# A vision tower with a mixture of experts: first biases folded into the routed experts' first weights

## What was changed

The normalised features of a token sum to zero. So row 0 of each routed expert's first weights is subtracted from all its rows, which leaves the product as it was and frees row 0; the bias is written there, and the stored tokens have 1 as feature 0. The rows 0 of all experts are loaded, negated by VectorE, stored to `less_dram`, and added to the weights in SBUF by 15 DMAs of GpSimd's queue with `accum_op`; when all have landed, one DMA of the sync queue writes the biases. The bias matmuls, their selectors and the splitting go, and ScalarE scales the second weights of experts 7 to 14. The rest of the diff is declarations and semaphores merged or renamed.

```diff
@@ -387,6 +380,10 @@
         def expert_here(eng, e):
 
             eng.wait_ge(ld_w[e // 2 % (EARLY // 2)], 32 * (e // EARLY) + (16 if e == E - 1 else 32))
+
+        def all_scaled(eng):
+            eng.wait_ge(scaled, FC * (NS + E - len(MULT_ACT)))
+            eng.wait_ge(scaled_a, FC * len(MULT_ACT))
 
         def rows_written(eng):
 
...
@@ -438,6 +434,11 @@
 
             for e in range(EARLY):
                 load_expert(e)
+
+
+            sp.dma_start(less[:, :], experts.rearrange("(e p) n -> p e n", p=P)[0, :, 0:2 * F]).then_inc(ld_less, 16)
+            sp.wait_ge(less_done, 1)
+            sp.dma_start(less_dram, less[:, :]).then_inc(st_less, 16)
             sp.wait_ge(ct_mm, PAIRS)
             for e in range(EARLY, E):
                 load_expert(e)
...
@@ -454,6 +455,11 @@
             sp.wait_ge(xr_out, 3)
             sp.dma_start(x_dram[(TT - 1) * P:T, :], rows_st[0:LAST, TT - 1]).then_inc(st_x, 16)
 
+
+            sp.wait_ge(added, 16 * E)
+            sp.dma_start(wres[0:1, :].rearrange("p (e n) -> p e n", e=E)[:, :, 0:2 * F],
+                         bias1.rearrange("(o e) n -> o e n", o=1)).then_inc(ld_rte, 16)
+
             sp.wait_ge(comb_done, 2)
             for q in range(4):
                 rows = comb_dram.rearrange("e (t q c) -> e t q c", q=4, c=32)[:, :, q, :]
...
@@ -546,6 +552,15 @@
                 expert_here(pool, e)
                 times_mult(wres[:, e * WC + W1C:(e + 1) * WC], mult[:, e * FC:(e + 1) * FC])
 
+            def less_first(e):
+
+                expert_here(pool, e)
+                if e == 0:
+                    pool.wait_ge(st_less, 16)
+                nc.gpsimd.dma_start(
+                    wres[:, e * WC:e * WC + W1C].rearrange("p (c n) -> p c n", c=DC),
+                    less_dram[e:e + 1, :].unsqueeze(1).to_broadcast([P, DC, 2 * F]), accum_op=ALU.add).then_inc(added, 16)
+
             def sums(n):
                 pool.wait_ge(op_done, DC * (n + 1))
                 pool.tensor_tensor(half(hs, n), xc[:, n], half(h1, n), ALU.add).then_inc(sum_done, 1)
...
@@ -561,30 +576,20 @@
                 nc.gpsimd.tensor_tensor(sq[:, 0, c], h1[:, c, 0:HT], h1[:, c, 0:HT], ALU.mult).then_inc(ln2.sq, 1)
             sums(0)
             shared_mult(1)
-            pool.wait_ge(ld_rte, 48)
+            pool.wait_ge(ld_rte, 32)
             pool.tensor_copy(tri_bf[:, :], rte[:, C_TRI:C_TRI + P]).then_inc(tri_done, 1)
+
+            pool.wait_ge(ln2.out, DC)
+            for e in range(0, 6):
+                less_first(e)
             sums(1)
-
             pool.wait_ge(ln2.rs, 2)
-            for e in range(NMULT):
-                expert_mult(e)
+            for e in range(6, 11):
+                less_first(e)
             pool.wait_ge(ln3.rs, 1)
-            pool.tensor_copy(bias_t[:, :], bias_f[:, :]).then_inc(bias_step, 1)
-            pool.wait_ge(bias_step, 1)
-            pool.tensor_tensor(bias_r, bias_f[:, :], bias_t[:, :], ALU.subtract).then_inc(bias_step, 1)
-            pool.wait_ge(bias_step, 2)
-            pool.tensor_copy(bias_t[64:96, :], bias_r[64:96, :]).then_inc(bias_step, 1)
-            pool.wait_ge(bias_step, 3)
-            pool.tensor_copy(bias_t[32:64, :], bias_r[32:64, :]).then_inc(bias_done, 1)
-            pool.wait_ge(bias_done, 1)
-            pool.tensor_tensor(bias_f[64:96, :], bias_r[64:96, :], bias_t[64:96, :], ALU.subtract).then_inc(bias_step, 1)
-            pool.wait_ge(bias_step, 4)
-            pool.tensor_copy(bias_t[64:96, :], bias_f[64:96, :]).then_inc(bias_done, 1)
-            pool.wait_ge(bias_done, 2)
-            pool.tensor_scalar(sel[:, NCOPY:NT, 1], rte[:, C_TILE:C_TILE + E].unsqueeze(2).to_broadcast([P, E, TM]),
-                               rte[:, C_SELROW:C_SELROW + 1], None, ALU.is_equal).then_inc(sel_base, 1)
-
-            for e in range(NMULT, E):
+            for e in range(11, E):
+                less_first(e)
+            for e in range(E - len(MULT_ACT)):
                 expert_mult(e)
 
             def gather(i):
...
@@ -754,8 +759,18 @@
                 act.wait_ge(xr_mm, r + 1)
                 n = 2 if r < 2 else 1
                 rows = P if r < 2 else LAST
-                nc.scalar.activation(rows_st[0:rows, 2 * r:2 * r + n].rearrange("p t d -> p (t d)"),
-                                     ps[0:rows, 2, 0:n * D], ACT.Copy).then_inc(xr_out, 1)
+
+                nc.scalar.activation(rows_st[0:rows, 2 * r:2 * r + n, 0], ones_bf[0:rows, 0:n], ACT.Copy)
+                nc.scalar.activation(rows_st[0:rows, 2 * r:2 * r + n, 1:D],
+                                     ps[0:rows, 2, 0:n * D].rearrange("p (t d) -> p t d", t=n)[:, :, 1:D],
+                                     ACT.Copy).then_inc(xr_out, 1)
+
+            def expert_mult(e):
+                expert_here(act, e)
+                for f in range(FC):
+                    at = e * WC + W1C + f * D
+                    nc.scalar.activation(wres[:, at:at + D], wres[:, at:at + D], ACT.Copy,
+                                         scale=mult[:, e * FC + f:e * FC + f + 1]).then_inc(scaled_a, 1)
 
             def unit(k, u, e, n):
                 j = u % 2
...
@@ -766,6 +781,11 @@
                                      bias=stage[:, e, WC + j:WC + j + 1]).then_inc(gel_done, 1)
                 if k in (1, 2, 3):
                     rows_out(k - 1)
+                if 3 <= k < 7:
+                    if k == 3:
+                        act.wait_ge(ld_rte, 32)
+                    for e in MULT_ACT[2 * k - 6:2 * k - 4]:
+                        expert_mult(e)
 
             shared_units(unit)
             act.wait_ge(gt, 2)
...
@@ -1020,6 +1040,9 @@
             def turn(p, par, ahead):
                 if ahead >= 3:
                     key_block(p + 3, 1 - par)
+                if p == PAIRS - 3:
+                    dve.wait_ge(ld_less, 16)
+                    nc.vector.tensor_scalar(less[:, :], less[:, :], -1.0, None, ALU.mult).then_inc(less_done, 1)
                 if ahead == 1:
                     attention_out(0, (0,))
                 if p >= 1:
...
@@ -1264,14 +1284,6 @@
                 dve.wait_ge(tab_out, 5)
                 nc.vector.tensor_tensor(dest_i[:, :], tab[:, 0], rte[:, C_DUMP:C_DUMP + NT],
                                         ALU.max).then_inc(idx_done, 1)
-
-            def selectors():
-                dve.wait_ge(sel_base, 1)
-                dve.wait_ge(own_done, 2)
-                for level, at, lo, hi in ((0, 0, 0, NT), (1, 0, NT, NOVER)):
-                    nc.vector.tensor_scalar(sel[:, at:at + hi - lo, level],
-                                            owner_f[:, lo:hi].unsqueeze(2).to_broadcast([P, hi - lo, TM]),
-                                            rte[:, C_SELROW:C_SELROW + 1], None, ALU.is_equal).then_inc(sel_over, 1)
 
             def routing(k):
                 if k == 1:
...
@@ -1291,7 +1303,6 @@
                     owners()
                     tables()
                     softmax_start()
-                    selectors()
 
             def unit(k, u, e, n):
                 j = u % 2
...
@@ -1769,19 +1780,15 @@
                 if i >= 2:
                     pe.wait_ge(a_done, i - 1)
                 if i == 0:
-                    pe.wait_ge(bias_done, 2)
-                    pe.wait_ge(sel_base, 1)
-                    pe.wait_ge(sel_over, 2)
-                    pe.wait_ge(scaled, FC * (NS + E))
+                    pe.wait_ge(ld_rte, 48)
+                    all_scaled(pe)
                 if i == E:
                     pe.wait_ge(ld_copy, 32 * NCOPY)
                 if i == 0:
                     pe.wait_ge(idx_done, 1)
-                for half_rows, level in ((slice(0, TM), 0), (slice(TM, P), 1)):
-                    mm(ps[half_rows, 4 + i % 2, :], sel[0:BIAS_ROWS, column(i), level], bias_t[:, :], True, False)
                 for c in range(DC):
                     for rows, weights in weights_1(i, c):
-                        last = mm(ps[rows, 4 + i % 2, :], xT[:, i % 2, c, rows], weights, False, c == DC - 1)
+                        last = mm(ps[rows, 4 + i % 2, :], xT[:, i % 2, c, rows], weights, c == 0, c == DC - 1)
                 last.then_inc(f1_mm, 1)
 
             def gated_transposed(i):
...
@@ -1914,19 +1921,15 @@
         weights(e) + [columns(b1[e][F:]), columns(b1[e][:F]), columns(mult[e])], axis=1) for e in range(NS)], axis=1)
     arrays["experts"] = np.concatenate([np.concatenate(weights(e), axis=1) for e in range(NS, NE)])
     arrays["mults"] = np.concatenate([columns(mult[e]) for e in range(NS, NE)], axis=1)
-    bias1 = np.zeros((BIAS_ROWS, 2 * F), f32)
-    for q in range(3):
-        bias1[32 * q:32 * q + E] = b1[NS:]
-    arrays["bias1"] = bias1
+    arrays["bias1"] = b1[NS:]
     e_, q_ = np.arange(E), np.arange(TOPK * TT)
     token = (q_ % TT)[None, :] * P + p
-    selrow = np.where((p % 32 < E) & (p < BIAS_ROWS), p % 32, -1)
     arrays["rtes"] = np.concatenate([
```

(55 more changed lines are left out.)

## The computation

```python
h = _layernorm(h + _L0_attn_ref(h, ...), axis=-1)      # no scale, no offset: features sum to zero
h = _layernorm(h + _L0_ffn_ref(h, ...), axis=-1)

# in _L0_ffn_ref
h = jnp.einsum('td,efd->etf', xt, fc1_w) + fc1_b[:, None, :]
xh, g = (h[..., :F], h[..., F:])
a = jax.nn.gelu(g, approximate=False) * xh * geglu_mult[:, None, :]
yexp = jnp.einsum('etf,edf->etd', a, fc2_w) + fc2_b[:, None, :]
y = jnp.einsum('etd,te->td', yexp, comb)
```

## Where the time went without the edit

| | |
|---|---|
| median of 3 runs | 224.33 us (224.29 to 229.33) |
| the profiled execution, its time | 225.24 us |
| its span | 223.4 us |
| TensorE matmuls busy | 211.3 us, 95% |
| weight loads busy | 136.6 us, 61% |
| VectorE busy | 100.8 us, 45% |
| ScalarE busy | 90.4 us, 40% |
| GpSimd busy | 110.4 us, 49% |
| chain that ended last | TensorE 85%, VectorE 6%, DMA 3% |

### Its profile

How to read it: one execution, slowest core, us unless ns; L and a number is a source line. 1 busy time by engine, 2 the same in 40 slices (tenths; PEclk the granted TensorE clock), 3 DMA queues, 4 the chain that set the end, 5 groups by cost and what they waited for, 6 DMA issues and landing times.

```text
span 223.4 us, 4408 instructions
## 1 busy us (share of the span) xinstructions
PE 211.3 (95%) x1585; PEld 136.6 (61%) x1585; DVE 100.8 (45%) x288; ACT 90.4 (40%) x211; POOL 110.4 (49%) x145
## 2 busy tenths in 40 slices
PE   7999899999998999999999998998999999998992
PEld 4776577678786666767776733444544455455681
DVE  4075562848854252554799824422202222230044
ACT  2003634578867343445311621343343444334023
POOL 0040007269797039479999774134566551156000
PEclk9999999999999999999999999999999999999799
DMA  6999999300000697000200133179753120112733
GB/s 227 403 393 384 368 427 422 125 4 3 1 4 3 240 427 319 3 0 3 95 15 0 45 98 95 32 309 327 256 208 106 60 88 23 48 50 104 221 119 108
DMA packets 11648, 34.44 MB, mean 154 GB/s; under 512 B 2426, under 2 KB 4139, under 8 KB 11628
## 3 DMA queue, kind: packets, MB, share of 16 engines
q1 hardware_dynamic: 9612, 28.66, 33.8%
q0 software_dynamic: 2016, 5.51, 8.2%
HBM read 25.43 MB, written 4.01 MB: 132 GB/s over the span
## 4 chain that ended last, share of the span: by engine, by line
PE 85%; DVE 6%; DMA 3%; issue 2%; ACT 2%; another core or an unknown queue 1%; POOL 1%; ACTq 0%; DVEq 0%
PE ps L362 75%; PE ps L1750 2%; PE ps L1561 2%; PE ps L1574 2%; PE ps L1794 2%; DMA embed_sb<-embed 2%; DMA embed_sb<-x_dram,gather_i 1%; PE ps L1494 1%; DVE embed_sb L1229 1%; DVE ln_mem L938 1%; POOL embed_sb L593 1%; DVE ln_rs L906 1%; PE ps L1665 1%; DVE embed_sb L1047 0%
## 5 line engine op out<-in xcount | busy, mean ns | idle before, releaser
L362 PE MATMUL ps<-wres,cT 128*64 (+1 forms) x360 | 65.9, 468 | 0.6 <-DVE cT L1329 0.6
L362 PEld LDWEIGHTS ps<-wres,cT 128*64 128x64 f32 (+1 forms) x360 | 25.8, 131 | 25.8 <-issue 17.9
L602 POOL DMA_INDIRECT y_dram<-ln_mem,dest_i x21 | 20.6, 982 | 31.8 <-ACT ln_mem L792 28.1
L538 POOL TENSOR_SCALAR wres<-wres,mult 128x256 f32<-128x256 f32 x30 | 29.1, 988 | 3.7 <-DVE ln_rs L929 3.7
L1322 DVE TENSOR_TENSOR h<-ps,h 128x256 f32<-128x256 f32 x21 | 8.2, 420 | 46.0 <-PE ps L1794 21.8
L593 POOL DMA_INDIRECT embed_sb<-x_dram,gather_i x21 | 20.6, 979 | 9.1 <-issue 5.5
L370 POOL TENSOR_TENSOR wres<-wres,cst_sb 128x148 f32<-128x148 f32 x16 | 10.3, 665 | 23.1 <-DVE wres L960 19.7
L786 ACT ACTIVATE h<-ps 128x256 f32<-128x256 f32 x21 | 7.9, 383 | 30.2 <-PE ps L362 22.7
L362 PE MATMUL ps<-h,stage 128*128 128x296 f32 x64 | 18.0, 419 | 0.0
L792 ACT ACTIVATE ln_mem<-ps 128x256 f32<-128x256 f32 x21 | 8.0, 385 | 14.9 <-PE ps L362 13.3
L362 PEld LDWEIGHTS ps<-h,stage 128*128 128x128 f32 x64 | 11.7, 190 | 3.7 <-issue 0.4
(11 more groups left out here) (216 smaller groups left out, 375.2 us busy)
## 6 DMA issues: line engine op xcount, KB each, us to landing
wres<-experts SPq DMA_DIRECT2D x15, 768.0 KB, 13.1
embed_sb<-embed SPq DMA_DIRECT2D x6, 416.0 KB, 5.3
wres<-ut SPq DMA_DIRECT2D x3, 768.0 KB, 8.9
stage<-shared SPq DMA_DIRECT2D x2, 771.0 KB, 12.9
wres<-y_dram SPq DMA_DIRECT2D x4, 384.0 KB, 4.4
stage<-wres SPq DMA_DIRECT2D x2, 512.0 KB
f1v<-fc_v SPq DMA_DIRECT2D x1, 512.0 KB
f2u<-fc_u SPq DMA_DIRECT2D x1, 512.0 KB
```

The costliest lines, as they stand in the source:

```text
L362: return nc.tensor.matmul(o, w, x, start=start, stop=stop)
L538: pool.tensor_scalar(w[:, f * D:(f + 1) * D], w[:, f * D:(f + 1) * D], factors[:, f:f + 1], None, ALU.mult).then_inc(scaled, 1)
L602: pool.indirect_dma_start(out=y_dram[:, :], out_offset=bass.IndirectOffsetOnAxis(ap=dest_i[:, column(i):column(i) + 1], axis=0), in_=ys[:, ...
```

## On the chip

Change in run time: +1.6%.

| | before | after |
|---|---|---|
| median | 224.31 us | 228.89 us |
| lowest to highest, 10 runs each | 223.21 to 229.33 us | 226.48 to 232.19 us |
| the profiled execution, its time and span | 225.24 and 223.4 us | 231.24 and 229.4 us |

The ratio is 1.0165, 95% interval 1.0108 to 1.0222: slower, where 218.0 us had been predicted.

A forecast was written before the change was run, and what follows sets the result against it. TensorE was taken to bound the kernel: 224.3 us less 7.1 us of bias matmuls, plus 0.8 us for waits on scatters and gathers, gave 218.0 us, range 216 to 223 us.

The forecast's parts named there:

- What bounds the kernel: Routed tiles: TensorE bounds the kernel, the chain of waits being almost only matmuls, 5.75 us per pair beside transposes.
- The bias matmuls' price: Routed tiles: four bias matmuls per pair cost 0.68 us, 7.1 us over ten and a half pairs; upper bound 8.3 us.
- the sum: Whole kernel: 224.3 us less 7.1 us for bias matmuls, plus 0.8 us for waits on scatters and gathers.
- The adds' DMA time: GpSimd's queue: 15 adding DMAs, 7.9 MB, 26 us at the queue's earlier rate, doubled to 52 us for reading two operands.
- That the adds fit, behind matmuls, before the first routed tile needs them: Before the routed tiles: adds may start soon after 71 us, first routed tile's matmuls at 135 us, so 52 us fit.
- The prediction's slow case: First routed tile: it waits for adds ending at about 150 us, kernel about 235 us; slower by over 2%: 0.12.
- GpSimd and ScalarE: Before the gathers: GpSimd's 15 issues take 17 us, its scaling ends no later than 123.8 us; mostly idle ScalarE takes sixteen scalings.
- The way to a slower kernel: First routed tile waits because adds run at a third of plain rate or GpSimd's issues stall; slower by over 2%: 0.12.

## Looking back

### Why the prediction was wrong

The main cause of the slower time: the 15 adding DMAs kept the 16 DMA engines full until 131.6 us, which is 2 us past the moment at which the first routed tile had started before (129.5 us), and the load of the biases had to wait for the last of them and took 3.9 us more. The tiles started 6.0 us late, and in both profiles of the changed kernel the first pair ran at half clock behind the wait. With the adds turned into plain writes of the same size and number the kernel took 0.9815 of the time before; with each add covering half of its bytes 0.9877; with the adds left out 0.9774; as changed 1.0165. With the adds kept and only the biases' load left out it was 0.9971. Each ratio is against the kernel before on the same chip. So of the 3.9% between the kernel as changed and the one without adds about half, 1.9%, hangs on that small load behind the last add, and the other half on the adds themselves.

- **What bounds the kernel: right.** The prediction named TensorE; the routed tiles after are the same back-to-back matmuls, 5.31 us of them in a steady pair.
- **The bias matmuls' price: mis-sized.** The prediction took 0.68 us in each pair of tiles, 7.1 us in all; a steady pair lost 0.44 us (5.75 to 5.31), times 10.5 is 4.6 us. What it had wrong is the first layer's price as twice the second's, 3.38 us: alone it takes 3.65 us. 4.06 us with the bias matmuls less 3.65 us without is 0.41 us. Their busy time on the page, 8.3 us, was further off. With the adds left out, the whole change took 4.6 us off the kernel (221.00 against 225.57 us), where the sum had 6.3.
- **The adds' DMA time: right, on the high side.** The estimate was 52 us of all engines. They raised their queue's share of the span from 8.2% of 223.4 us to 26.7% of 229.4 us, but both hold the 18.3 us of gathers and scatters, so the adds took about 43 us: 61.3 - 18.3, or 183 GB/s. The plain writes took 39.5 - 18.3 = 21.2 us, 371 GB/s. Byte for byte an add cost twice a write, as assumed, and not because its packets were smaller: at the same 2 KB an adding packet took 178 ns and a plain one of the sync queue 84 ns. The Trainium skill, "Collectives: The Full Stack", "The bandwidth ceiling: the fold count and why AG ≠ RS ≠ AR", says of collectives in a ring that the reducing one gets half the rate of the copying one, since its add reads two sources; the ratio here agrees, the reason no run here shows.
- **That the adds fit, behind matmuls, before the first routed tile needs them: this step failed, in three places.** First, the deadline. The prediction took 135 us for the first routed tile's matmuls. That was the second pair of tiles; the first ran its first layers from 129.5 us, ahead of the stretch from which the prediction's row was taken. Second, the engines were not free. From about 74.5 to 131.6 us there are 57 us; the adds' 43 us share them with the seven late experts' loads, 5.5 MB, 12.9 us at the 427 GB/s that the loads reach. 43 + 12.9 = 56 us: full, and all but the adds' rate could be read from the profile before. Third, the hop at the end. The bias load can only be issued when the last add has landed, and took 3.9 us; with it, the adds would have had to be done by 125.6 us. Without that load the kernel took 0.9971 of the time before, the adds being as late as ever.
- **What a late start costs: left out.** The prediction's slow case had the wait alone. In the profile of the changed kernel TensorE's granted clock fell to 0.50 at the end of the wait, and the first pair took 6.53 us instead of the 3.58 us that it took at clock 1.00 without the bias load. So 6.0 us of lateness at the first pair were 7.8 us at the second, though the bias matmuls were gone.
- **GpSimd and ScalarE: right.** The prediction had 15 issues at 1.1 us, 17 us, and no later end of the scalings. It was 18.7 us, and GpSimd's scalings ended at 115.4 us, ScalarE's at 123.9 us, both ahead of the gathers' landing at 131.0 us. The first add issues seem to have cost a little: from 80 to 90 us TensorE was busy for 8.59 us against 9.70 before and with the cheaper plain writes, and the gathers were issued 0.5 us later.
- **The way to a slower kernel** had been named: the first tile waits for the adds. It was given with 150 us as the adds' end and 235 us as the time, at a third of the plain rate. The mechanism happened at half the plain rate, with the end at 131.6 us; the chance for slower was too small, for the case needed no slow DMAs, only a deadline read right.

The Trainium skill, "DMA: Bandwidth & Descriptors", "Rules for kernel authors", says that DMAs of SP, ACT and GpSimd all run on the same 16 engines and that spreading them brings no bandwidth. The trace agrees: from 90 to 100 us, with loads and adds in flight, the share was 1.07 and the rate 316 GB/s, between the 418 GB/s of loads with plain writes and the 207 GB/s of adds alone.

What stays open: how much of the loss a kept clock would have given back. Fill matmuls in the wait did not keep it (1.0143 against 1.0121 for the changed kernel on the same chip), so that was not tested. Nor is it shown that the first pair ran at the low clock in every execution: the two profiles of the changed kernel are of executions of 231.24 and 229.96 us. The mean granted clocks of the executions of 226 to 229 us, 0.970 to 0.985, speak for it, as the profile of 229.96 us with its slow first pair has 0.985.

### What to carry to other kernels

When work moves from a compute engine to the DMA queues, write down the deadline of the first consumer from a trace window that begins ahead of it, and fill the stretch up to it with everything that the 16 DMA engines carry: the new transfers at their own rate, the old ones, and any small load that can only be issued behind the last. A gain on the path of 4.6 us here was worth less than a stretch that was full to 2 us past its deadline, with a load of 3.9 us behind it. An add in place of a write doubled a transfer's DMA time here, so price it from plain transfers of the same bytes times two.

### What the runs showed of the hardware

- Adding DMAs from HBM into SBUF (packets of 2 KB, one source row broadcast to 128 partitions) ran at 207 GB/s with hardly anything else in flight, 178 ns a packet; the same DMAs without the add (packets of 4 KB, 159 ns), together with loads, at 418 GB/s. GpSimd took 1.20 us to issue one of 512 KB with the add, 0.72 us without it, and 0.86 us for an adding one of 256 KB.
- A load of 30 KB to a single partition took 3.9 us from issue to the matmul that waited for it, though the DMA engines were not full any more (share 0.63 and less). In the kernel with plain writes it took 3.2 us from issue to landing.
- The granted clock fell to 0.50 where TensorE did nothing but 0.87 us of transposes from 129.2 to 135.5 us. Without the bias load, where it did nothing from 129.0 to 131.8 us and the tiles began at 132.9 us, it stayed at 1.00. With 2.68 us of fill matmuls up to 131.7 us, and only 0.87 us of transposes from there to 134.2 us, it still fell to 0.61, and fill matmuls issued behind that point ran at the low clock and delayed the work.
